# A graph kernel: the sort's counts of odd groups on partitions 64 up, and block numbers of a d-pass step in two words

**Profiler page.** The page is one execution under the profiler, slowest core; times in us unless marked ns, Lnnn a source line. Parts: engine busy times, 40 slices in busy tenths (PEclk is TensorE's granted clock), DMA queues, the critical chain, the costliest instruction groups (busy, mean ns, idle before and its releaser), DMA issues.

```text
span 5562.6 us, 124920 instructions
## 1 busy us (share of the span) xinstructions
PE 3622.8 (65%) x25820; PEld 2390.6 (43%) x25881; DVE 3731.2 (67%) x15368; ACT 965.5 (17%) x2597; POOL 2824.5 (51%) x3351
## 2 busy tenths in 40 slices
PE   3655555564665666544857776666788877768777
PEld 2444444433444444432245555542555554422232
DVE  8866666668999999968665555543677774442223
ACT  2000000011221212100022222210555550000000
POOL 0677777766777777726787777710333330000000
PEclk9999999999999999976867777767999995579999
DMA  1111111135555555537769888984677775549776
GB/s 43 30 30 31 34 30 30 30 112 102 125 125 125 126 125 125 116 55 227 225 186 266 259 260 255 251 209 194 188 218 217 218 208 121 156 190 390 305 296 272
DMA packets 903712, 904.88 MB, mean 163 GB/s; under 512 B 336882, under 2 KB 805874, under 8 KB 903089
## 3 DMA queue, kind: packets, MB, share of 16 engines
q1 hardware_dynamic: 608892, 693.76, 40.0%
q0 software_dynamic: 92464, 100.07, 9.3%
q10 hardware_dynamic: 202224, 109.47, 6.9%
HBM read 644.83 MB, written 257.98 MB: 162 GB/s over the span
## 4 chain that ended last, share of the span: by engine, by line
DVE 22%; DMA 21%; PE 18%; POOL 15%; issue 15%; ACTq 3%; ACT 3%; DVEq 2%; SPq 0%; another core or an unknown queue 0%; POOLq 0%
POOL slots L564 13%; DMA h_d<-WK 12%; PE ps L1919 5%; DMA WK<-A_sd 5%; DVE WK L1112 5%; PE ps L2075 4%; DVE WK L1089 3%; DVE WK L1107 3%; DMA WK<-A_ds 2%; PE ps L1868 2%; POOL F L610 2%; ACTq L518 2%; DVE WK L1420 1%; DVE WK L1424 1%; ACT WK L1680 1%
## 5 line engine op out<-in xcount | busy, mean ns | idle before, releaser
L610 POOL DMA_INDIRECT F<-p_d,srci x832 | 828.5, 996 | 221.8 <-issue 190.7
L564 POOL DMA_INDIRECT slots<-small x782 | 810.5, 1036 | 231.6 <-issue 231.6
L601 POOL DMA_INDIRECT F<-y_d,NR x832 | 806.4, 969 | 222.0 <-issue 191.3
L1919 PE MATMUL ps<-WK,xb 128*64 128x512 bf16 (+3 forms) x2049 | 510.5, 374 | 97.8 <-DMA WK<-A_sd 41.6
L1838 PE MATMUL ps<-WK 128*128 128x64 f32 x1664 | 408.4, 427 | 136.1 <-ACT WK L1576 135.3
L1762 PE MATMUL ps<-WK 25*128 25x25 f32 x1564 | 342.3, 384 | 237.3 <-DVE WK L923 237.3
L2075 PE MATMUL ps<-F,WK 128*128 128x64 bf16 x4224 | 403.6, 217 | 89.1 <-DVE WK L1089 37.6
L1762 PEld LDWEIGHTS ps<-WK 25*128 25x128 f32 x1564 | 336.9, 327 | 261.9 <-DVE WK L923 134.3
L1838 PEld LDWEIGHTS ps<-WK 128*128 128x128 f32 x1664 | 370.4, 328 | 158.5 <-issue 158.5
L1089 DVE TENSOR_SCALAR WK<-iotab,slm 128x128 bf16<-128x128 bf16 x1408 | 341.4, 306 | 135.2 <-PE ps L2075 135.2
L1107 DVE SCALAR_TENSOR_TENSOR WK<-WK,ps 128x128 f32<-128x128 f32 x1248 | 422.8, 339 | 1.8 <-DMA A_sd<-WK 1.3
(11 more groups left out here) (395 smaller groups left out, 7578.4 us busy)
## 6 DMA issues: line engine op xcount, KB each, us to landing
WK<-A_sd SPq DMA_DIRECT2D x125, 832.0 KB, 7.8
WK<-A_sd SPq DMA_DIRECT2D x125, 768.0 KB, 7.7
WK<-dlrow_d SPq DMA_DIRECT2D x624, 128.0 KB
A_sd<-WK SPq DMA_DIRECT2D x939, 64.0 KB
WK<-A_ds SPq DMA_DIRECT2D x50, 832.0 KB, 7.9
h_d<-WK ACTq DMA_DIRECT2D x208, 192.0 KB
WK<-h_d SPq DMA_DIRECT2D x208, 192.0 KB, 3.8
g_d<-WK POOLq DMA_DIRECT2D x208, 192.0 KB
```

The lines of the kernel that those rows point to most:

```text
L564: nc.gpsimd.indirect_dma_start(out=slots, out_offset=bass.IndirectOffsetOnAxis(ap=idx[0:lanes, b, k:k + 1], axis=0), in_=rec[0:lanes, b, k ...
L601: nc.gpsimd.indirect_dma_start(out=l_y[:, n % 4, k, :], out_offset=None, in_=table, in_offset=bass.IndirectOffsetOnAxis(ap=yidx[:, n * H + ...
L610: nc.gpsimd.indirect_dma_start(out=pgr[:, n % 3, k, :], out_offset=None, in_=p_d, in_offset=bass.IndirectOffsetOnAxis(ap=srci[:, n * H + k ...
L1919: last = nc.tensor.matmul(ps[0:rows, c, 0:c_w], lhs, rows_in[:, j % 5, c_at - at:c_at - at + c_w], start=begin, stop=end)
```

**Timings so far.**

| what | us |
|---|---|
| time before, median of 3 runs (5555.65 to 5580.25) | 5577.66 |
| the profiled execution, its own time | 5564.25 |
| the profiled execution, span | 5562.6 |
| PE busy | 3622.8 |
| DVE busy | 3731.2 |
| ACT busy | 965.5 |
| POOL busy | 2824.5 |

**Task.**

```python
edge_index = jnp.stack([src, dst])
deg = jnp.maximum(jax.ops.segment_sum(jnp.ones(dst.shape, jnp.float32), dst, num_segments=3125), 1.0)
deg_isqrt = deg ** (-0.5)
x = _layernorm(x + _L0_gnn_ref(edge_type_12, edge_index, x, ...), axis=-1)
x = _layernorm(x + _L1_gnn_ref(x, edge_index, ...), axis=-1)
x = _layernorm(x + _L2_gnn_ref(x, src, dst, deg_isqrt[:, None], node_vec1, ...), axis=-1)
x = _layernorm(x + _L3_gnn_ref(edge_index, x, ...), axis=-1)
...
# in _L1_gnn_ref, the part that the d pass computes
h2 = jnp.concatenate([h, msg[rows_dom]], axis=-1) @ W_gconv + b_gconv
h2 = jax.nn.relu(_bn(h2, g2, be2))
agg = jax.ops.segment_sum(h2, rows_src, num_segments=n)
```

**Modification.** In the sort, counts, sums, one-hots and looked-up counts of even groups stay on partitions 0 to 24, those of odd groups go to partitions 64 to 88, so C has half as many columns; its unused partitions are set to zero by GpSimd, the odd half gets the bin start plus the even half's total. In the d pass a step has two words instead of one: each holds a source block in its low five bits, a destination block in the next five, and a source block from bit ten up.

```diff
...
 GE = GT * ET
+IH = IT // 2
+UP = 64
+BOTH = UP + (N + P - 1) // P
 BINS = NB * NB
...
 STEPS_D = (MT + LAG + 3) // 4 * 4
+TOP = 10
 TRASH = 8
...
         srci = sb("srci", [P, RC * P], i32)
-        words = sb("words", [1, 4 * P + STEPS_D], i32)
+        words = sb("words", [1, 4 * P + 2 * STEPS_D], i32)
         small = sb("small", [P, 1800])
...
         dbf, sbf, key = (rn.take(ET, IC) for _ in range(3))
-        C = F[0:NB, 0:(IT + 1) * NB].rearrange("p (t s) -> p t s", s=NB)
+        C = F[0:BOTH, 0:(IH + 1) * NB].rearrange("p (t s) -> p t s", s=NB)
+        at_half = [slice(UP * b, UP * b + NB) for b in range(2)]
         krow = rr.take(ET, 2 * GE, f16).rearrange("p (b n) -> p b n", b=2)
-        drow = rr.take(NB, 2 * GE, bf16).rearrange("p (b n) -> p b n", b=2)
+        drow = rr.take(BOTH, 2 * GE, bf16).rearrange("p (b n) -> p b n", b=2)
         ohS = rr.take(ET, 2 * GT * NB, bf16).rearrange("p (b t s) -> p b t s", b=2, s=NB)
         ohD = rr.take(ET, 2 * GT * NB, bf16).rearrange("p (b t s) -> p b t s", b=2, s=NB)
-        ohT = rw.take(NB, 2 * GE).rearrange("p (b n) -> p b n", b=2)
-        cg = rw.take(NB, 2 * GT * NB).rearrange("p (b n) -> p b n", b=2)
+        ohT = rw.take(BOTH, 2 * GE).rearrange("p (b n) -> p b n", b=2)
+        cg = rw.take(BOTH, 2 * GT * NB).rearrange("p (b n) -> p b n", b=2)
         sm = Region(small)
...
         rt2 = sm.take(NB, 2)
+        first_n = sm.take(NB, NB)
+        count_v = sm.take(NB, NB)
+        start_n = sm.take(BOTH, NB)
+        pcol_up = sm.take(BOTH, 1)
         tri8 = sm.take(P, TC, i32)
...
         dlm2, same2 = (small[:, k * 160:k * 160 + TILES - MA * AT] for k in range(2))
-        pairs, dwords = words[:, 0:4 * P], words[:, 4 * P:4 * P + STEPS_D]
-        wt_tmp = [WK[0:1, k * MT:(k + 1) * MT] for k in range(3)]
+        pairs, dwords = words[:, 0:4 * P], words[:, 4 * P:4 * P + 2 * STEPS_D]
         fill = F[:, 0:RC * P * 4].bitcast(i32)
...
 
-            return load(eng, dwords, i * 4, 4, 2 ** 30 - 1)
-
-        def block_of(word, at):
-
-            return nc.s_assert_within((word >> (5 * at)) & 31, 0, NB - 1, skip_runtime_bounds_check_because="fields of a word of blocks")
+            return load(eng, dwords, i * 8, 8, 2 ** (TOP + 5) - 1)
+
+        def block_number(field):
+            return nc.s_assert_within(field, 0, NB - 1, skip_runtime_bounds_check_because="fields of a word of blocks")
+
+        def src_block(words, k):
+
+            return block_number(words[k // 2] >> TOP if k % 2 else words[k // 2] & 31)
+
+        def dst_block(words, pair):
+
+            return block_number((words[pair] >> 5) & 31)
 
...
             pool.wait_ge(S("filled"), 16)
+            after(pool, "key")
+            nc.gpsimd.memset(F[0:BOTH, 0:(IH + 1) * NB], 0.0).then_inc(S("C_set"), 1)
             after(pool, "gate")
...
                 sp.dma_start(krow[:, b, :], kd[:, b * GE:(b + 1) * GE].to_broadcast([ET, GE])).then_inc(S(f"krow{b}"), 16)
-                sp.dma_start(drow[:, b, :], dd[:, b * GE:(b + 1) * GE].to_broadcast([NB, GE])).then_inc(S(f"krow{b}"), 16)
+                sp.dma_start(drow[at_half[b], b, :], dd[:, b * GE:(b + 1) * GE].to_broadcast([NB, GE])).then_inc(S(f"krow{b}"), 16)
             with sp.Fori(1, IG // 2) as i:
...
                     sp.dma_start(krow[:, b, :], kd[:, bass.ds((i * 2 + b) * GE, GE)].to_broadcast([ET, GE])).then_inc(S(f"krow{b}"), 16)
-                    sp.dma_start(drow[:, b, :], dd[:, bass.ds((i * 2 + b) * GE, GE)].to_broadcast([NB, GE])).then_inc(S(f"krow{b}"), 16)
+                    sp.dma_start(drow[at_half[b], b, :], dd[:, bass.ds((i * 2 + b) * GE, GE)].to_broadcast([NB, GE])).then_inc(S(f"krow{b}"), 16)
 
...
             link(V.memset(C[:, 0, :], 0.0))
-            zero = WK[0:NB, 2000:2000 + IT]
+            zero = WK[0:BOTH, 2000:2000 + IH]
             link(V.memset(zero, 0.0))
             for s in range(NB):
-                last = V.tensor_tensor_scan(C[:, 1:IT + 1, s], C[:, 1:IT + 1, s], zero, 0.0, ALU.add, ALU.add)
+                last = V.tensor_tensor_scan(C[:, 1:IH + 1, s], C[:, 1:IH + 1, s], zero, 0.0, ALU.add, ALU.add)
                 link(last)
 
-            count_v, T_v, S_v, E_v = C[:, IT, :], tot[:, 0], tot[:, 1], tot[:, 2]
+            T_v, S_v, E_v = tot[:, 0], tot[:, 1], tot[:, 2]
+            link(V.tensor_copy(first_n, C[at_half[1], IH, :]))
+            link(V.tensor_tensor(count_v, C[at_half[0], IH, :], first_n, ALU.add))
             link(V.memset(one25, 0.0))
...
             mark(V.tensor_tensor(E_v, S_v, count_v, ALU.add), "bins")
-            mark(V.tensor_tensor(C[:, 0:IT, :], C[:, 0:IT, :], S_v.unsqueeze(1).to_broadcast([NB, IT, NB]), ALU.add), "based")
+            link(V.memset(start_n, 0.0))
+            link(V.tensor_copy(start_n[at_half[0]], S_v))
+            link(V.tensor_tensor(first_n, C[at_half[0], IH, :], S_v, ALU.add))
+            link(V.tensor_copy(start_n[at_half[1]], first_n))
+            link(V.tensor_scalar(pcol_up, pcol[0:BOTH], float(-UP), None, ALU.add))
+            mark(V.tensor_tensor(C[:, 0:IH, :], C[:, 0:IH, :], start_n.unsqueeze(1).to_broadcast([BOTH, IH, NB]), ALU.add), "based")
 
...
                     dve.wait_ge(S("looked"), g - 1)
-                V.tensor_scalar(ohT[:, b, :], drow[:, b, :], pcol[0:NB, :], None, ALU.is_equal).then_inc(S("ohT"), 1)
+                V.tensor_scalar(ohT[at_half[b], b, :], drow[at_half[b], b, :], (pcol, pcol_up)[b][at_half[b], :], None, ALU.is_equal).then_inc(S("ohT"), 1)
                 V.tensor_tensor(ohS[:, b], sbf[:, gs].unsqueeze(2).to_broadcast([ET, GT, NB]),
...
             sb4 = tab[:, 2 * NT:3 * NT].rearrange("o (n k) -> o n k", k=H)
-            link(V.scalar_tensor_tensor(out=wt_tmp[0], in0=sb4[:, :, 3], scalar=32.0, in1=sb4[:, :, 2], op0=ALU.mult, op1=ALU.add))
-            link(V.scalar_tensor_tensor(out=wt_tmp[1], in0=wt_tmp[0], scalar=32.0, in1=sb4[:, :, 1], op0=ALU.mult, op1=ALU.add))
-            low, high = (WK[0:1, (3 + k) * MT:(4 + k) * MT].bitcast(i32) for k in range(2))
-            link(V.scalar_tensor_tensor(out=low, in0=wt_tmp[1], scalar=32.0, in1=sb4[:, :, 0], op0=ALU.mult, op1=ALU.add))
+            pair2 = pairs.rearrange("o (n k) -> o n k", k=2)[:, 0:MR, :]
+            dw = dwords.rearrange("o (n k) -> o n k", k=2)
             link(V.memset(dwords, 0))
-            link(V.tensor_copy(dwords[:, LAG:LAG + MT], low))
-            pair2 = pairs.rearrange("o (n k) -> o n k", k=2)[:, 0:MR, :]
-            link(V.scalar_tensor_tensor(out=wt_tmp[0][:, 0:MR], in0=pair2[:, :, 1], scalar=32.0, in1=pair2[:, :, 0], op0=ALU.mult, op1=ALU.add))
-            link(V.tensor_scalar(high[:, 0:MR], wt_tmp[0][:, 0:MR], float(2 ** 20), None, ALU.mult))
-            link(V.tensor_tensor(dwords[:, 1:1 + MR], dwords[:, 1:1 + MR], high[:, 0:MR], ALU.bitwise_or))
+            for k in range(2):
+                link(V.scalar_tensor_tensor(out=dw[:, LAG:LAG + MT, k], in0=sb4[:, :, 2 * k + 1], scalar=float(2 ** TOP), in1=sb4[:, :, 2 * k],
+                                            op0=ALU.mult, op1=ALU.add))
+            for k in range(2):
+                link(V.scalar_tensor_tensor(out=dw[:, 1:1 + MR, k], in0=pair2[:, :, k], scalar=32.0, in1=dw[:, 1:1 + MR, k],
+                                            op0=ALU.mult, op1=ALU.add))
             rt4 = tab[:, NT:2 * NT].rearrange("o (n k) -> o n k", k=H)
...
             after(act, "key")
+            act.wait_ge(S("C_set"), 1)
             with act.Fori(0, IG // 2) as i:
...
                     act.wait_ge(S("counted"), g + 1)
-                    nc.scalar.activation(C[:, bass.ds(g * GT + 1, GT), :], ps[0:NB, 2 + b, 0:GT * NB].rearrange("p (t s) -> p t s", s=NB),
+                    nc.scalar.activation(C[at_half[b], bass.ds(i * GT + 1, GT), :], ps[at_half[b], 2 + b, 0:GT * NB].rearrange("p (t s) -> p t s", s=NB),
                                          ACT.Copy).then_inc(S("C_in"), 1)
...
             for b in range(2):
-                nc.scalar.activation(cg[:, b, :].rearrange("p (t s) -> p t s", s=NB), C[:, b * GT:(b + 1) * GT, :], ACT.Copy).then_inc(S("cg"), 1)
+                nc.scalar.activation(cg[at_half[b], b, :].rearrange("p (t s) -> p t s", s=NB), C[at_half[b], 0:GT, :], ACT.Copy).then_inc(S("cg"), 1)
             with act.Fori(1, IG // 2) as i:
...
                     act.wait_ge(S("looked"), g - 1)
-                    nc.scalar.activation(cg[:, b, :].rearrange("p (t s) -> p t s", s=NB), C[:, bass.ds(g * GT, GT), :], ACT.Copy).then_inc(S("cg"), 1)
+                    nc.scalar.activation(cg[at_half[b], b, :].rearrange("p (t s) -> p t s", s=NB), C[at_half[b], bass.ds(i * GT, GT), :], ACT.Copy).then_inc(S("cg"), 1)
 
...
                 for k in range(GT):
-                    last = nc.tensor.matmul(ps[0:NB, 2 + b, k * NB:(k + 1) * NB], ohD[:, b, k, :], ohS[:, b, k, :], start=True, stop=True)
```

(9 more changed lines are left out.)

**Forecast.** It took GpSimd's scatters to pace what follows the sort's prefix stage, and TensorE's sequencer to be partly exposed in the d pass: 31 + 19 + 1 = 51 us off 5577.66 gives 5526 us, range 5495 to 5556.

**Effect.** New time over old: 0.9875, so faster.

The kernel after takes 5503.74 us (median of 4 runs, 5499.91 to 5504.52); the kernel before took 5577.26 us (median of 4, 5555.65 to 5580.25). The ratio is 0.9875, with a 95% interval of 0.985 to 0.990, so 56 to 84 us are gone. The profiled execution of after has a span of 5501.8 us beside 5562.6 us, which is 60.8 us less; the one of before lay 13 us under the median of its runs.

A forecast was written before the change was run, and what follows sets the result against it.

The forecast's parts named there:

- the sort's term: Sort's prefix stage: half the columns on more partitions, less seven small vector operations; 31 us reach the end.
- The d pass's term: d pass: fewer sequencer operations unpacking block numbers between TensorE's matmuls, 38 us, of which half, 19 us, counts as gain.
- The running sums half as long: Sort's prefix stage on VectorE: running sums (44.5 us) and adding start values (20.5 us) each halve, 32.4 us gone.
- The clearing on GpSimd hidden: Sort: GpSimd's new clearing of the counts starts early, beside the transposes, and ends before the first count is copied.
- The scatter paces the rest and the gain reaches the end: After the prefix stage: GpSimd's scatters, 810.5 us busy, start earlier without becoming slower, so 31 us reach the end.
- The 1 us for the building of the words: Building the d pass's words: three short vector operations fewer, 1 us saved.
- 3 x 352 x 36 ns = 38 us of sequencer time: d pass, TensorE's sequencer: four of seven ALU operations per tile group remain, at 36 ns each, so 38 us go.
- The 183.9 us: d pass: idle time of line 2075's weight loads before "issue", taken as sign that much of the sequencer time is exposed.
- I take half: d pass: half of the 38 us sequencer saving counts, 19 us, as VectorE waits and other loops hold some steps.
- The other side: Whole kernel: late clearing costs up to 10 us, d pass gains nothing, lower clock late; about 5600 us, slower 0.04.
- The 45 us: Last stages: cost if a denser TensorE is granted a lower clock, part of the case for about 5600 us.

**Why the prediction was right in its time, and where its steps missed.**

The forecast was 5526 us in a range of 5495 to 5556 us, 51 us less than before, and faster was given 0.83. Measured were 5503.74 us, 73.5 us less. The direction and the range hold. Of the sum, the sort's term is right. The d pass's term, 19 us, is half of what came, and it is luck that it wasn't further off: its price and its count were too low, its share too high, and these errors work against each other.

**Main cause.** The gain is two stretches. The prefix stage of the sort lets the scatter start at 135.6 instead of 164.6 us, 29.0 us earlier. And the tail of the d pass, 160 steps of three matmuls for each of four tiles, falls from 267.2 to 229.4 us, 37.8 us, since TensorE's sequencer has two single register operations a step between its matmuls instead of seven. With a mask put back on the odd fields, which makes it six a step and leaves the rest of the change as it is, the tail took 265.8 us. With the sort half alone the kernel took 0.996 of before (0.9945 to 0.9975), with the two words alone 0.9925 (0.9905 to 0.9944); multiplied they give 0.9885, and the whole change measured 0.9875 (0.985 to 0.990). In the two profiled executions the span fell by 60.8 us: 18.5 us are there when the d pass begins, 37.8 us come in the tail and 5.2 us behind it, and the steps with rows lose 0.7 us.

**The running sums half as long: right.** The forecast took half of 44.5 and of 20.5 us, 32.4 us, less 1.4 us for seven small operations. Measured: 24.3 and 10.3 us, so 30.4 us are gone; a sum of 391 columns takes 972 ns and one of 782 took 1778, so not quite half, with a fixed part of some 0.16 us in each (an estimate: twice 972 less 1778 ns). The scatter started 29.0 us earlier, which leaves 1.4 us for the small operations, as forecast. The Trainium skill, "VectorE: DVE Perf Modes", in the section "Why `tensor_reduce` can't reduce along partition axis", says that the engine streams along the free dimension and that each partition lane is a pipeline of its own; by that, columns cost and partitions don't, and the trace agrees: 89 partitions instead of 25, and about half the time.

**The clearing on GpSimd hidden: right.** It ran from 16.5 to 24.8 us, and the first copy of counts comes ten microseconds later.

**The scatter paces the rest and the gain reaches the end: right for the most part.** The scatter took 811.3 us busy as against 810.5, and the stage kept its 1011 us. With the sort half alone the span fell by 24.4 us of the 29.0. In the kernel after the d pass starts 18.5 us earlier than before, with the sort half alone 24.6 us and with the mask put back 27.1 us, though all three have the same sort. The largest piece of the difference is GpSimd's later stretch of 832 gathers from p_d: 1188.5 us in the kernel after (2464.7 to 3653.2) and 1180.0 before, but 1179.6 and 1180.9 with the sort half alone and with the mask put back. So it differs between executions of the same instructions and isn't a cost of the change; why isn't shown. The 1 us for the building of the words wasn't measured apart.

**"3 x 352 x 36 ns = 38 us of sequencer time": this step failed, twice.** First the count: a shift with no mask behind it was folded into the fused operation that forms the address, so five of seven operations a step went, not three (704 left of 2464). With the mask put back on the shifted fields there were six a step again, and the tail took 265.8 us, all but 1.4 us of the old 267.2. Second the price: 36 ns is what the record of an operation lasts, but from the start of one to the start of the next the trace shows 97 ns (4643.118 and 4643.215 us in the tail before; the median is 97 ns in the steps with rows, too, mostly at the full clock, and in the tail, at the half). Five operations less, two fused ones about 40 ns longer each, is 5 x 97 - 2 x 40 = 405 ns a step, and where nothing else waits a step did fall from 1.39 to 0.97 us (weight loads from 4644.49 to 4645.88 before, 4641.10 to 4642.07 after). About 0.08 us of it a step goes to the longer load of eight words instead of four (593 instead of 331 ns, and the gap every fourth step is 1.27 instead of 0.96 us), and more to waits for the tiles' fetches, put down at 16.9 us instead of 5.5. The tail gained 0.24 us a step. The 183.9 us for which weight loads "sat idle" before "issue" was no measure of what is exposed: over the tail, where the gain lies, that figure rose from 85.9 to 112.2 us.

The Trainium skill, "Perfetto Trace Analysis", section "Sequencer-only Instruction (DRAIN, etc)" under "Per-engine timelines", says that the profiler reports the execution alone and that fetch, decode and the waits around it are not in the record. By that rule the pace of such a stream is longer than its durations, and the trace agrees with 97 ns beside 36.

**"I take half", with the steps with rows among the gainers: this step failed too.** The 208 steps with rows gained nothing: 676.5 us before, 677.2 after, 674.4 with the two words alone, 672.9 with the mask put back. What was taken from TensorE came back as its wait for VectorE's second addition, over these steps 76.8 us before and 115.1 after, and 75.4 with the mask put back. The forecast had named this wait and the loops behind it, but still took half of the whole as exposed. So the forecast was 19 us where the tail alone gave 37.8 us, from a price almost three times too low, a count too low and a share too high: of 352 x 405 ns = 143 us of sequencer time about a quarter reached the end.

**What does hold the steps with rows: in part open.** The chain of waits by line, over 3950 to 4560 us of the kernel before and 3933 to 4543 us of the kernel after:

```profile
by line: ACTq L518 13.6%; issue 11.7%; DVE WK L1420 10.0%; DVE WK L1424 10.0%; ACT WK L1680 9.1%; PE ps L2089 7.7%; PE ps L2087 7.6%; PE ps L2075 7.0%; ACTq L468 6.5%; ACT WK L1638 5.6%; PE ps L2088 5.5%; PE ps L2064 1.8%; ACTq L161 0.9%; P
```
```profile
by line: ACTq L533 19.1%; DVE WK L1443 12.9%; DVE WK L1447 12.9%; issue 12.8%; ACT WK L1704 11.7%; ACT WK L1662 7.6%; ACTq L476 5.3%; PE ps L2111 5.0%; PE ps L2113 5.0%; PE ps L2112 3.7%; ACTq L165 0.9%; ACTq L112 0.7%; PE ps L2099 0.5%; DV
```

In the kernel after it goes from ScalarE's issue of two fetches (L533) and its copy of the products (L1704) over VectorE's additions (L1443, L1447) back to ScalarE (L1662); TensorE's products take 14% and its tile sums 0.5%, where they took 21% and 7.0% before. One more copy of 0.38 us on ScalarE made these steps 43 us longer, 0.21 us each, which puts ScalarE near the limit, but with 0.17 us of room on average, so the loop isn't alone. Issuing ScalarE's fetches from SyncE made them 103 us longer, with waits for the rows' loads in front of TensorE's transposes; this was meant to free the loop and blocked another queue, so a kernel with the loop really shortened wasn't measured. Six more transposes a step didn't make them longer (664.5 us), but in that run the granted clock was 1.00 instead of 0.93 and TensorE was busy no longer than without them (511.5 beside 515.7 us), so it doesn't say how much room TensorE has, and a part of the clock in the length of these steps isn't ruled out.

**The other side** was given as a late clearing, no gain in the d pass and a lower clock later. Only its second part came, and only for the steps with rows. The clock was lower in the profiled run of the kernel after, 0.779 against 0.884 on average, but not in the last stages (behind the tail 0.90 beside 0.89) and at no cost that shows: it was 0.50 instead of 1.00 from 1240 to 2371 us, where GpSimd's gathers from y_d took 1131.0 us against 1129.3, and another run of that kernel at 0.883 took 5504.52 us, beside 5503.45 us. The 45 us that the forecast gave for it had no row behind them.

**What to carry to other kernels.**

Where short matmuls alternate with register arithmetic, as in this tail, count the sequencer's operations and price each from start to start, not by its duration; and lay fields out so that one is at the top of its word, because here a bare shift was folded into the operation of the address and a shift with a mask was not. Ask of each stage by itself whether that engine sets its length: the same saving gave more than half of itself (0.24 of 0.41 us a step) in the stage where TensorE went nearly alone and nothing in the one where it waited for others anyway. Before moving an issue to a queue that looks free, see what stands behind it in that queue.

**What the runs showed of the hardware.**

- A single register operation of TensorE's sequencer is recorded with 32 to 36 ns, and the next starts 97 ns after it, at the full and at the half clock of the array; a fused one of 46 ns also takes about 96 ns, one of 85 ns about 135 ns to the weight load after it.
- Loading eight words instead of four into its registers took 593 instead of 331 ns and lengthened the gap in TensorE's work from 0.96 to 1.27 us.
- Six more transposes a step went with a granted clock of 1.00 over 665 us, where the same steps without them were granted 0.93 and, with one more copy on ScalarE instead, 0.96; the work before this stretch was the same. Whether the added work was the reason isn't shown by one run.
- In the steps with rows a part of the register operations for the tile sums runs beside the transposes ahead of them (in the kernel after one starts at 4202.51 us, where the weights of the transposes load from 4202.45 us and those of the tile sums from 4203.14 us).
- Four fetches issued one behind another on SyncE's queue took 1.96 us, 0.49 us each; two on ScalarE's took 0.85 to 0.92 us.
